# A fused RWKV and quantized feed-forward kernel: backward numerator weighted on GpSimd, a subtraction on ACT, and the image step last

## The chip, the cores and the metric

The kernel runs on one core of one Trainium2 chip. The metric is the device time of one execution in microseconds (us). The engines are TensorE (PE, with PEld for its weight loads), VectorE (DVE), ScalarE (ACT), GpSimd (POOL) and SyncE (SP); each runs its own queue of instructions in order, and they meet in semaphores.

## The reference

Eight images become 16 tokens each by a blockwise cosine transform and a projection; each is joined with 512 text tokens, so there are 8 sequences of T = 528 tokens with 192 channels. On them run a bidirectional WKV attention, a squared-ReLU channel mix with a gate, and a quantized feed-forward network:

```python
def _wkv_scan(w, k, v):
    def step(carry, kv):
        a, b, m = carry
        kt, vt = kv
        mm = jnp.maximum(m + w, kt)
        e1 = jnp.exp(m + w - mm)
        e2 = jnp.exp(kt - mm)
        return ((e1 * a + e2 * vt, e1 * b + e2, mm), (a, b, m))
...
    M = jnp.maximum(jnp.maximum(mf, mb), kk)      # kk = k + u
    ef, eb, ec = jnp.exp(mf - M), jnp.exp(mb - M), jnp.exp(kk - M)
    y = (ef * af + eb * ab + ec * vt) / (ef * bf + eb * bb + ec)
...
    x = x + sr * y @ Wo_a.T
    h = _ln(x, ln2_w, ln2_b)
    kf = jnp.square(jax.nn.relu(h @ Wk_f.T))
    x = x + jax.nn.sigmoid(h @ Wr_f.T) * (kf @ Wv_f.T)
...
    xq = _quant_act(x0, alpha_a1)                  # round(clip(x / a, -8, 7))
    x1 = jnp.einsum('bsd,hd->bsh', xq, wq1) * alpha_w1 * alpha_a1.mean() + b1
    hq = _quant_act(jnp.clip(gelu(x1), -10, 10), alpha_a2)
    x2 = jnp.einsum('bsh,dh->bsd', hq, wq2) * alpha_w2 * alpha_a2.mean() + b2
```

Both the attention part and the feed-forward part are added to the layer-normed input's residual stream.

## The kernel before

There are three stages. The **projection** stage (to about 85 us) makes k, v and r for all tokens.

The **WKV** stage (about 85 to 256 us) lays channels over the 128 partitions and time along the row, in 12 slots (8 sequences of the first 128 channels, and 4 pairs of the last 64). It runs one round for each slot j, written out (`wkv_schedule`). In a round, DVE scans forward and backward: the denominator sums (`sums_b`, L690 and L691), the product of gains and values (`gain_values`, L696), the numerator sums (`sums_a_onward`, L701, `sums_a_back`, L705), then `weighted` (L711), which multiplies both directions' numerator states by their weights `mix`, and the envelope of slot j + 2 (`maxima`, `peaks`, `peaks_2`). Between the two numerator scans stands `finish` of slot j - 1: two products by the inverse of the denominator (L717, L718). POOL makes the differences that ACT exponentiates (`arguments`), weights the denominator states (`weighted`, L433) and the own term (`own`, L416), and divides (`divide`, L438 and L440): y = (den·inverse - 2)·(num·inverse) with the sign turned, one Newton step. ACT runs the Exps (`decays`, `mixes`, `gains`) and `invert` (L1012, L1014). PE makes the arguments of the gains for slot j + 1 in PSUM (`gain_arguments`, L1200 and L1201) and then adds states and own term of slot j (`sums`, L1209): first two pieces for the denominator, then two for the numerator. The gains, numerator states and sums share PSUM; `gain_arguments` of slot j + 1 waits for `finish` of slot j - 1 (`den_scaled`, `y_scaled`).

The **feed-forward** stage (about 256 us to the end) goes over steps: eight texts of four tiles of 128 tokens, and the image step of one tile that holds the image tokens of all eight sequences. `mlp_schedule` lists the order of the steps, and every engine calls `round_of(now, last, then, before)` for each: `now` is the step in the channel mix (`squared_in`, `gated_out`), `last` the step before it, in the quantized network (`turn_x`, `up`, gelu, `scale_hidden`, `round_hidden`, `hidden`, `down`, `scaled_out`), `then` the step after it (attention output, second norm, `turn_z`), `before` the one whose output POOL adds (`finish`). The order is written as

```python
order = [mlp(0, 0, 0), mlp(None)] + [mlp(b, b // 2, b % 2) for b in range(1, B)]
```

with `mlp(None)` the image step: text 0, image, text 1 to text 7. After text 7 nothing is left to run beside it; this end is called the drain below. SP stores a step's output once POOL has added it (`out_ready`), a text as one DMA of 384 KB, the image as eight of 12 KB.

## Time and profile before

| | |
|---|---|
| Time, median of 3 runs | 512.37 us (510.77 to 513.52) |
| The profiled execution: its time, its span | 513.53 us, 511.4 us |
| PE busy | 422.1 us (83%) |
| DVE busy | 388.8 us (76%) |
| POOL busy | 281.2 us (55%) |
| ACT busy | 250.2 us (49%) |

How to read it: the shares are means over three stages with different limits, and say little about any of them. The profile therefore is read by windows of the span first, then by the timeline of one engine within a stage, where an idle time in brackets names the engine and line that ended it. The granted clock of a window is the mean of PE's clock over it, as a share of 2.4 GHz. A busy POOL or PE is a model of the end in part; a start is not.

### The profile page before, as it was taken

The page shows a single profiled execution, that of the slowest core. Times are in us where ns is not written, and L with a number is a line of the kernel's source. Part 1 is how long each engine was busy: PE and PEld are TensorE (multiplying, and loading weights), DVE is VectorE, ACT ScalarE, POOL GpSimd, SP SyncE. Part 2 cuts the span into 40 slices and gives each one's busy share as a digit, 9 for nine tenths or more (in the row PEclk, how much of TensorE's full clock was granted, in tenths as well). Part 3 has the DMA queues.
Part 4 walks back from the last instruction along what each step waited for, and adds up shares of the span by engine and source line. Part 5 has one row for each costly group of instructions (what it writes and reads, how often), then busy time and mean ns, then how long its engine had stood idle before and what let it go on. Part 6 is the DMA issues. An engine that isn't in the chain of part 4 may idle for free.

```text
span 511.4 us, 6817 instructions
## 1 busy us (share of the span) xinstructions
PE 422.1 (83%) x2395; PEld 315.8 (62%) x2395; DVE 388.8 (76%) x805; ACT 250.2 (49%) x373; POOL 281.2 (55%) x282
## 2 busy tenths in 40 slices
PE   5899896688878887877568976999999999999933
PEld 5654344466656665656445844868787878785912
DVE  5779977999999999897264466567887879695652
ACT  1257674533433343341124335657576767676532
POOL 2133522899999998986222153435566464746051
PEclk9999997988988897989757978999999999999976
DMA  8700000000000000000040000000000010001000
GB/s 329 215 0 1 1 2 0 1 0 1 1 0 1 1 0 0 0 1 0 1 163 1 0 1 0 33 7 2 32 2 33 0 32 1 32 1 33 0 32 31
DMA packets 10609, 12.66 MB, mean 25 GB/s; under 512 B 720, under 2 KB 9296, under 8 KB 10576
## 3 DMA queue, kind: packets, MB, share of 16 engines
q1 hardware_dynamic: 9712, 9.77, 5.8%
q10 hardware_dynamic: 864, 2.47, 1.2%
q8 instruction: 19, 0.31, 0.3%
q14 instruction: 14, 0.11, 0.1%
HBM read 8.99 MB, written 3.24 MB: 24 GB/s over the span
## 4 chain that ended last, share of the span: by engine, by line
PE 65%; DVE 18%; issue 8%; ACT 5%; POOL 2%; DMA 1%; ACTq 0%; POOLq 0%; DVEq 0%
PE psum L1138 14%; PE psum L1283 13%; PE psum L1209 9%; PE psum L1200 5%; PE psum L1201 4%; PE psum L1287 3%; PE psum L1322 2%; PE psum L1311 2%; PE psum L1132 2%; PE psum L1312 2%; PE psum L1237 2%; PE psum L1238 2%; DVE psum L696 1%; DVE arena L670 1%; DVE arena L690 1%
## 5 line engine op out<-in xcount | busy, mean ns | idle before, releaser
L1283 PE MATMUL psum<-vf_w,arena 128*128 128x192 f32 x396 | 72.3, 333 | 2.7 <-ACT arena L1045 2.0
L1283 PEld LDWEIGHTS psum<-vf_w,arena 128*128 128x128 f32 x396 | 65.8, 194 | 4.8 <-ACT arena L1045 2.4
L1209 PE MATMUL psum<-arena,id 128*128 128x272 f32 (+1 forms) x240 | 60.9, 403 | 7.7 <-DVE arena L711 7.7
L1200 PE MATMUL psum<-k_all,id 128*128 128x272 f32 (+1 forms) x96 | 39.0, 497 | 29.7 <-DVE arena L717 25.9
L1209 PEld LDWEIGHTS psum<-arena,id 128*128 128x128 f32 x240 | 47.6, 199 | 17.3 <-DVE arena L711 8.5
L1040 ACT ACTIVATE arena<-psum,bias 128x512 f32<-128x512 f32 (+1 forms) x54 | 34.9, 652 | 31.9 <-PE psum L1138 31.9
L1056 ACT ACTIVATE arena<-psum,col,scale 128x512 f32<-128x512 f32 (+1 forms) x54 | 36.0, 745 | 21.9 <-PE psum L1312 21.5
L1200 PEld LDWEIGHTS psum<-k_all,id 128*128 128x128 f32 x96 | 22.5, 245 | 38.2 <-issue 33.8
L471 POOL TENSOR_SCALAR rs<-mv 128x4 f32<-128x4 f32 (+1 forms) x9 | 2.4, 266 | 76.6 <-DVE mv L794 76.6
L421 POOL TENSOR_TENSOR arena<-arena 128x1056 f32<-128x1056 f32 x12 | 23.4, 1948 | 25.3 <-DVE psum L676 25.3
L1138 PE MATMUL psum<-z,kf_w 128*128 128x512 f16 x150 | 35.6, 399 | 1.6 <-ACT z L938 1.6
L1201 PE MATMUL psum<-arena,z 128*128 128x272 f32 (+1 forms) x96 | 36.6, 470 | 0.0
L1005 ACT ACTIVATE psum<-psum 128x1056 f32<-128x1056 f32 x12 | 12.4, 1035 | 49.1 <-PE psum L1201 49.1
L433 POOL TENSOR_TENSOR arena<-arena 128x1056 f32<-128x1056 f32 x12 | 27.0, 2247 | 3.7 <-DVE arena L691 3.7
L856 DVE TENSOR_SCALAR arena<-arena,aq 128x1024 f32<-128x1024 f32 (+1 forms) x27 | 20.2, 766 | 10.7 <-ACT arena L1056 10.7
L486 POOL TENSOR_TENSOR hid<-hid,arena 128x192 f32<-128x192 f32 x33 | 19.7, 624 | 15.1 <-DVE arena L868 15.1
L995 ACT ACTIVATE arena<-arena,rate 128x1056 f32<-128x1056 f32 x12 | 14.1, 1175 | 28.3 <-POOL arena L421 28.3
L1138 PEld LDWEIGHTS psum<-z,kf_w 128*128 128x128 f16 x150 | 15.0, 102 | 20.3 <-ACT arena L1040 3.7
L425 POOL TENSOR_TENSOR arena<-arena 128x1056 f32<-128x1056 f32 x12 | 26.9, 2245 | 0.0
L1201 PEld LDWEIGHTS psum<-arena,z 128*128 128x128 f32 x96 | 23.4, 244 | 5.6
L490 POOL TENSOR_TENSOR arena<-arena 128x512 f32<-128x512 f32 (+1 forms) x18 | 17.1, 967 | 17.7 <-ACT arena L1040 17.7
L393 POOL TENSOR_SCALAR rs<-mv 128x4 f32<-128x4 f32 (+1 forms) x9 | 3.7, 413 | 41.9 <-DVE mv L533 41.9
(177 smaller groups left out, 1134.3 us busy)
## 6 DMA issues: line engine op xcount, KB each, us to landing
hid<-txt SPq DMA_DIRECT2D x8, 384.0 KB, 3.7
out<-hid SPq DMA_DIRECT2D x8, 384.0 KB, 2.6
arena<-kf_src ACTq DMA_DIRECT2D x1, 768.0 KB, 7.0
arena<-w SPq DMA_DIRECT2D x1, 768.0 KB, 6.0
arena<-rows SPq DMA_DIRECT2D x1, 672.0 KB, 4.4
arena<-attn_w ACTq DMA_DIRECT2D x1, 576.0 KB, 4.7
vf_w<-vf_src ACTq DMA_DIRECT2D x1, 576.0 KB, 9.4
arena<-tok_w SPq DMA_DIRECT2D x1, 576.0 KB, 11.2
```

The lines of the kernel that those rows point to most:

```text
L421: nc.gpsimd.tensor_tensor(halves(decay[par]), excl(env[par]), incl(env[par]), ALU.subtract).then_inc(decay_arg, 1)
L425: nc.gpsimd.tensor_tensor(halves(mix[par])[:, 0:2], excl(env[par]), twice(peak[par]), ALU.subtract).then_inc(mix_arg, 1)
L433: nc.gpsimd.tensor_tensor(excl(sbk[par]), halves(mix[par])[:, 0:2], excl(sbk[par]), ALU.mult).then_inc(den_parts, 1)
L486: nc.gpsimd.tensor_tensor(tile(hid, s.tile + q), tile(hid, s.tile + q), y2[:, q], ALU.add).then_inc(out_ready, 1)
L856: V.tensor_scalar(ge[:, g:g + 2, 0:s.nw], ge[:, g:g + 2, 0:s.nw], aq[:, 3:4], aq[:, 4:5], ALU.mult, ALU.min).then_inc(ge_scaled, 1)
L1040: A.activation(kf[:, g, 0:s.nw], bank[4 + g % 2][:, 0:s.nw], ACT.Relu, bias=bias[:, 6 + g:7 + g], scale=1 / WSCALE).then_inc(kf_relu, 1)
L1056: A.activation(ge[:, g, 0:s.nw], bank[UP_BANK[g]][:, 0:s.nw], ACT.Gelu, bias=b1s[:, g:g + 1], scale=scale1[:, g:g + 1]).then_inc(gelu_read ...
L1138: mm = pe.matmul(dst, w[:, ww, cols], zt[:, zz, rhs], start=i == 0, stop=i == 4)
L1200: pe.matmul(gain[par][:, cols], id32[:], slot(k_all, j)[:, at:at + n], start=True, stop=False)
L1201: mm = pe.matmul(gain[par][:, cols], minus_id, env[par][:, cols], start=False, stop=True)
L1209: mm = pe.matmul(gain[par][:, cols], id32[:], part, start=i == 0, stop=i == 2)
L1283: pe.matmul(ps[:, 0:C], kf[:, g, cols], vf_w[:, g], start=g == 0, stop=g == G - 1)
```

## The change

Two edits that don't touch each other.

In the WKV stage, the backward numerator scan writes its result to SBUF (`parts_a`, one column longer) and not back to PSUM, DVE's `weighted` multiplies the forward half only, and POOL multiplies the backward half in place (`weighted_back`), last in its round. PE waits for that with a semaphore of its own (`num_back`) ahead of the numerator's sums. The subtraction of 2 in `divide` leaves POOL and becomes an ACT copy with a bias (`correction`), between `mixes` and `gains`.

In the feed-forward stage the image step moves from the second place to the last. Every engine has its own order for the round in which the image is `now` and text 7 is `last`. Some buffers of the image step differ, so that it does not wait for those of text 7: `hidden_of`, `turned_x`, `down_tiles`. ACT squares all six groups of the image. The image's output is stored by two DMAs of 48 KB, last.

```diff
+        hq_img = kf.rearrange("p g n -> p (g n)")[:, 0:G * P // 2].bitcast(BF16).rearrange("p (g n) -> p g n", g=G)
...
-            order = [mlp(0, 0, 0), mlp(None)] + [mlp(b, b // 2, b % 2) for b in range(1, B)]
+            order = [mlp(b, b // 2, b % 2) for b in range(B)] + [mlp(None)]
...
+            def weighted_back(j, par):
+                pool.wait_ge(sums_a_ready, j + 1)
+                pool.wait_ge(mix_exp, j + 1)
+                nc.gpsimd.tensor_tensor(parts_a[:, T + 1:2 * T + 1], halves(mix[par])[:, 1], parts_a[:, T + 1:2 * T + 1], ALU.mult).then_inc(num_back, 1)
...
             def divide(j):
-                pool.wait_ge(den_scaled, j + 1)
                 pool.wait_ge(y_scaled, j + 1)
-                nc.gpsimd.tensor_scalar(near_one, near_one, 2.0, None, ALU.subtract).then_inc(minus_two, 1)
                 pool.wait_ge(minus_two, j + 1)
...
                 if j:
                     divide(j - 1)
+                weighted_back(j, par)
...
                 g = gain[par][:, B0:B0 + T][:, ::-1]
-                V.tensor_tensor_scan(g, halves(decay[par])[:, 1][:, ::-1], g, 0.0, ALU.mult, ALU.add).then_inc(sums_a_ready, 1)
+                at_least(dve, num_summed, j)
+                V.tensor_tensor_scan(parts_a[:, T:2 * T][:, ::-1], halves(decay[par])[:, 1][:, ::-1], g, 0.0, ALU.mult, ALU.add).then_inc(sums_a_ready, 1)
...
-                V.tensor_tensor(halves(parts_a), halves(mix[par])[:, 0:2], excl(gain[par]), ALU.mult).then_inc(num_parts, 1)
+                V.tensor_tensor(parts_a[:, 0:T], halves(mix[par])[:, 0], gain[par][:, 0:T], ALU.mult).then_inc(num_parts, 1)
...
+            def correction(j):
+                act.wait_ge(den_scaled, j + 1)
+                A.activation(near_one, near_one, ACT.Copy, bias=-2.0).then_inc(minus_two, 1)
...
                 pe.wait_ge(own_num, j + 1)
-                summed(PIECES[2:4], par, halves(parts_a), own_part, num_summed)
+                pe.wait_ge(num_back, j + 1)
+                summed(PIECES[2:4], par, _two(parts_a, 0, T + 1), own_part, num_summed)
...
+            def last_rounds(text, image):
+                quantize_x(text)
+                gate(image, 0)
+                turned(text)
+                residual3(image, 0)
+                statistics3(image, 0)
+                scale_hidden(text, 0)
+                quantize_x(image)
+                scale_hidden(text, 1)
+                turned(image)
+                round_hidden(text, 0)
+                round_hidden(text, 1)
+                scale_hidden(text, 2)
+                round_hidden(text, 2)
+                for pair in range(G // 2):
+                    scale_hidden(image, pair)
+                for pair in range(G // 2):
+                    round_hidden(image, pair)
+                scaled_out(text)
+                scaled_out(image)
```

What this does to the queues, as the built programs have it. First POOL in a WKV round, from the weighting of the denominator states on (the numbers are lines, which moved; a name stands for the buffer's tensor: `arena` is the shared buffer, `k_all` holds y). Before:

```order
L433 TENSOR_TENSOR arena<-arena 128x2x528 [waits sums_b_ready,mix_exp]
L416 TENSOR_TENSOR z<-arena,v_all 128x528 [waits num_summed]
L438 TENSOR_SCALAR arena<-arena 128x528 [waits y_scaled,den_scaled]
L440 TENSOR_TENSOR k_all<-arena 128x528 [waits minus_two]
L421 TENSOR_TENSOR arena<-arena 128x1056 [waits sums_a_ready,peak_step]
```

After:

```order
L446 TENSOR_TENSOR arena<-arena 128x2x528 [waits sums_b_ready,mix_exp]
L428 TENSOR_TENSOR z<-arena,v_all 128x528 [waits num_summed]
L451 TENSOR_TENSOR k_all<-arena 128x528 [waits minus_two,y_scaled]
L424 TENSOR_TENSOR arena<-arena 128x528 [waits mix_exp,sums_a_ready]
L433 TENSOR_TENSOR arena<-arena 128x1056 [waits sums_a_ready,peak_step]
```

The scalar subtraction is gone, and the new product (L424) stands between the division and the next round's first difference.

Second, PE at the end of the program, from the turn of text 7's quantized input on (`turn_x`, `up`, `down`; `q_w` are the quantized weights, `xq` and `hq` lie in `arena`). Before, only text 7 is left:

```order
L1296 MATMUL psum<-idb,arena 128x128 [waits xq_ready,xq_padded]
L1297 MATMUL psum<-idb,arena 128x128
...
L1311 MATMUL psum<-arena,q_w 128x512 [waits gelu_ready,gated,xqt_ready]
L1312 MATMUL psum<-arena,q_w 128x512
...
L1322 MATMUL psum<-q_w,arena 128x192 [waits y2_ready,hq_ready]
L1322 MATMUL psum<-q_w,arena 128x192 x23
```

After, with the image's `gated_out` ahead:

```order
L1337 MATMUL psum<-vf_w,arena 128x192 [waits gated,gelu_ready,kf_ready]
...
L1352 MATMUL psum<-idb,arena 128x128 [waits xq_ready,xq_padded]
...
L1369 MATMUL psum<-arena,q_w 128x512 [waits gelu_ready,gated,xqt_ready]
...
L1352 MATMUL psum<-idb,arena 128x128 [waits y2_ready,xq_ready,xq_padded]
...
L1369 MATMUL psum<-arena,q_w 128x128 [waits gelu_ready,xqt_ready]
...
L1381 MATMUL psum<-q_w,arena 128x192 [waits y2_ready,xqt_ready,hq_ready]
L1381 MATMUL psum<-q_w,arena 128x192 x23
L1381 MATMUL psum<-q_w,arena 128x192 [waits hq_ready]
```

Text 7's turn and `up` now stand behind the image's `gated_out`, and the image's turn and `up` between text 7's `up` and its `down`.

Third, DVE there, from the scaling of text 7's hidden values on. Before:

```order
L856 TENSOR_SCALAR arena<-arena,aq 128x1024 [waits gelu_ready] x2
L861 TENSOR_SCALAR arena<-arena,aq 128x1024 [waits ge_scaled] x2
L856 TENSOR_SCALAR arena<-arena,aq 128x1024 [waits gelu_ready]
L861 TENSOR_SCALAR arena<-arena,aq 128x1024 [waits ge_scaled]
L868 TENSOR_TENSOR arena<-psum,scale 128x384 [waits down_done,out_ready]
```

After:

```order
L877 TENSOR_SCALAR arena<-arena,aq 128x1024 [waits gelu_ready]
L822 TENSOR_SCALAR arena<-hid,mv,rs 128x192 [waits powers3_ready]
L825 TENSOR_SCALAR arena<-arena 128x192 [waits xs_ready]
L828 TENSOR_SCALAR arena<-arena 128x192 [waits xq_turned,xs_clipped]
L877 TENSOR_SCALAR arena<-arena,aq 128x1024 [waits gelu_ready]
L834 COPY arena<-psum 128x2x128 [waits up_done,xq_turned]
L882 TENSOR_SCALAR arena<-arena,aq 128x1024 [waits ge_scaled] x2
...
L882 TENSOR_SCALAR arena<-arena,aq 128x2x128 [waits ge_scaled] x3
L889 TENSOR_TENSOR arena<-psum,scale 128x384 [waits down_done,out_ready]
```

The image's quantizing (L822 to L828) and the copy of its turn (L834) stand within text 7's scaling and rounding, and all of the image's rounding stands ahead of text 7's output (L889).

## Rows read from the trace of the kernel before

**Rows 1.** Windows: WKV, text rounds, drain; busy us (count) PE, PEld, DVE, ACT, POOL; PE clock, DMA
```profile
85.00:245.00 160.00, 126.22 (x480) 101.75 (x481) 149.55 (x154) 59.87 (x70) 137.90 (x82) 0.88 0.00 1
339.00:462.50 123.50, 123.41 (x870) 97.36 (x871) 98.40 (x252) 84.24 (x131) 70.88 (x93) 1.00 0.05 15
485.30:511.40 26.10, 9.23 (x47) 5.65 (x44) 11.14 (x21) 7.40 (x9) 8.99 (x15) 0.70 0.09 31
```

**Rows 2.** Timeline of DVE, WKV: start us, length, line, operation, [idle before <- releaser]
```profile
134.68 0.71 DVE L717 TENSOR_TENSOR arena<-psum,z 128x528 f32<-128x528 f32 x1 [0.47 <-ACT z L1014]
...
147.21 0.69 DVE L717 TENSOR_TENSOR arena<-psum,z 128x528 f32<-128x528 f32 x1
...
149.72 1.25 DVE L711 TENSOR_TENSOR arena<-arena,psum 128x1056 f32<-128x1056 f32 x1
```

**Rows 3.** Windows: the gain arguments of two rounds
```profile
135.54:139.17 3.63, 3.63 (x16) 3.10 (x17) 3.60 (x4) 0.71 (x2) 3.55 (x4) 1.00 0.00 0
199.63:206.26 6.63, 6.63 (x16) 5.22 (x17) 6.46 (x7) 0.00 (x0) 5.79 (x5) 0.54 0.00 0
```

**Rows 4.** Timeline of PE, the same two rounds
```profile
135.54 0.70 PE L1200 MATMUL psum<-k_all,id 128*128 128x272 f32 x2 [2.26 <-DVE arena L717]
...
139.17 3.70 PE L1209 MATMUL psum<-arena,id 128*128 128x272 f32 x16
...
199.63 1.24 PE L1200 MATMUL psum<-k_all,id 128*128 128x272 f32 x2 [3.37 <-DVE arena L717]
```

**Rows 5.** Waits, 105 to 231 us: us in total, times, longest
```profile
DVE arena L717 <- ACT z L1014: 2.7, 6, 0.6
```

**Rows 6.** One line, L717: count, ns min/median/max, first and last start
```profile
L717 DVE TENSOR_TENSOR arena<-psum,z x12: 690/708/708, 108.5 to 251.1; 128x528 f32<-128x528 f32 x12
```

**Rows 7.** Timeline of ACT and POOL, end of WKV
```profile
250.45 0.64 ACT L1014 ACTIVATE z<-z 128x528 f32<-128x528 f32 x1
...
252.61 1.53 POOL L438 TENSOR_SCALAR arena<-arena 128x528 f32<-128x528 f32 x1 [9.62 <-DVE arena L718]
254.22 1.30 POOL L440 TENSOR_TENSOR k_all<-arena 128x528 f32<-128x528 f32 x1
```

**Rows 8.** Timeline of PE, start of the feed-forward stage
```profile
277.52 3.81 PE L1283 MATMUL psum<-vf_w,arena 128*128 128x192 f32 x12 [2.04 <-ACT arena L1045]
...
281.67 2.14 PE L1283 MATMUL psum<-vf_w,arena 128*128 128x192 f32 x12
...
289.09 0.33 PE L1132 MATMUL psum<-id,arena 128*128 128x128 f16 x3
290.12 0.73 PE L1138 MATMUL psum<-kvr_w,kf_w 128*128 128x128 f16 x10 [0.70 <-ACT kvr_w L938]
...
336.65 0.83 PE L1132 MATMUL psum<-id,arena 128*128 128x128 f16 x12
...
339.09 6.65 PE L1138 MATMUL psum<-kvr_w,kf_w 128*128 128x512 f16 x30 [1.11 <-ACT kvr_w L938]
```

**Rows 9.** Timelines: ACT on the image, PE and POOL in the drain
```profile
293.04 0.90 ACT L1045 ACTIVATE arena<-arena 128x128 f32<-128x128 f32 x4
...
325.80 2.21 ACT L1056 ACTIVATE arena<-psum,col,scale 128x128 f32<-128x128 f32 x6 [0.18 <-PE psum L1312]
...
491.39 0.26 PE L1296 MATMUL psum<-idb,arena 128*128 128x128 bf16 x1 [5.91 <-DVE arena L807]
...
502.24 3.99 PE L1322 MATMUL psum<-q_w,arena 128*128 128x192 bf16 x24 [5.00 <-ACT arena L1063]
...
506.98 1.13 POOL L486 TENSOR_TENSOR hid<-hid,arena 128x192 f32<-128x192 f32 x2 [0.73 <-DVE arena L868]
```

**Rows 10.** Timeline of DVE, quantizing the input of texts 0 and 7
```profile
293.57 1.25 DVE L801 TENSOR_SCALAR arena<-hid,mv,rs 128x192 f32<-128x192 f32 x4 [1.66 <-POOL rs L475]
...
295.45 0.83 DVE L807 TENSOR_SCALAR arena<-arena 128x768 bf16<-128x768 f32 x1
...
487.47 2.32 DVE L801 TENSOR_SCALAR arena<-hid,mv,rs 128x192 f32<-128x192 f32 x4 [0.97 <-POOL rs L475]
```

More of the change, by code:

```diff
@@ L494, in round_of @@
                     powers3(last)
-                if before:
+                if now and now.image:
+                    pool.wait_ge(xs_ready, last.before + last.nt)
                     finish(before)
-                if last:
+                elif last and last.image:
+                    add_b2(before)
                     add_b2(last)
-                if now:
-                    for g in POOL_SQUARES:
-                        square(now, g)
-                if then:
-                    powers2(then)
-                    add_x2(then)
-                if last and not (now or then):
-                    finish(last)
+                    finish(before)
+                    finish(last)
+                else:
+                    if before:
+                        finish(before)
+                    if last:
+                        add_b2(last)
+                    if now:
+                        for g in POOL_SQUARES:
+                            square(now, g)
+                    if then:
+                        powers2(then)
+                        add_x2(then)
             pool.wait_ge(constants_ready, 1)
@@ L878, in round_of @@
                     quantize_x(last)
-                if then and short:
-                    residual2(then)
-                if last:
                     turned(last)
@@ L885, in round_of @@
                     prepare_scales()
-                if then and not (first or short):
+                if then and not first:
                     residual2(then)
@@ L1042, in squares @@
             def squares(s):
-                for g in ACT_SQUARES:
+                for g in range(G) if s.image else ACT_SQUARES:
                     act.wait_ge(kf_relu, s.n * G + g + 1)
@@ L1068, in round_of @@
                     squares(now)
+                if now and now.image:
+                    gate(now, 0)
                 if last:
@@ L1071, in round_of @@
                 for q in range(QT):
-                    if now and q < now.nt:
+                    if now and not now.image:
                         gate(now, q)
@@ L1302, in up @@
                 for g in range(G):
-                    if g == 0:
-                        at_least(pe, gated, s.before + s.nt)
+                    if s.image:
+                        pe.wait_ge(gelu_ready, s.n * G - G + g + 1)
+                    elif g == 0:
+                        at_least(pe, gated, (now if now and now.image else s).before + (now if now and now.image else s).nt)
                         at_least(pe, gelu_ready, s.n * G)
@@ L1317, in down @@
                 pe.wait_ge(hq_ready, s.n * (G // 2) + G // 2)
-                if not then:
-                    at_least(pe, y2_ready, s.before)
+                if not then and not s.image:
+                    pe.wait_ge(xqt_ready, s.n + 2)
+                    pe.wait_ge(y2_ready, s.before)
                 for q in range(s.nt):
                     for g in range(G):
-                        mm = pe.matmul(tile_pair(q // 2)[:, q % 2], hq[:, g, q * P:(q + 1) * P], q2_w[:, g], start=g == 0, stop=g == G - 1)
+                        mm = pe.matmul(down_tiles(s, q // 2)[:, q % 2], hidden_of(s)[:, g, q * P:(q + 1) * P], q2_w[:, g], start=g == 0, stop=g == G - 1)
                     mm.then_inc(down_done, 1)
             def round_of(now, last, then, before):
-                short = now and now.image
                 if now:
                     squared_in(now)
-                if then and short:
-                    attention_out(then)
+                if now and now.image:
+                    gated_out(now, last)
+                    for s, beside in ((last, now), (now, None)):
+                        turn_x(s)
+                        up(s, beside)
+                    for s in (last, now):
+                        down(s, None)
+                    return
+                if last and last.image:
+                    return
                 if last:
                     turn_x(last)
-                if then and (now or last) and not short:
+                if then and (now or last):
                     attention_out(then)
```

62 lines of the change are left out of this document (38 added, 24 removed).

## The prediction

> **What bounds the kernel now.** I first cut the span into stretches [rows 1], because the two edits lie in different ones. From 85 to 245 us (the WKV rounds) DVE is busy 149.55 of 160 us, POOL 137.90, PE 126.22 and ACT only 59.87. From 339 to 462.5 us (five text rounds of the feed-forward stage) PE is busy 123.41 of 123.50 us at a granted clock of 1.00: nothing there can become shorter unless PE work goes away. After 485.3 us (the drain of the last text step) PE is busy only 9.23 of 26.10 us: room for work of another step.
>
> Then the WKV rounds by one instruction a round, the first product of `finish` on DVE (L717) [rows 2]. From 134.68 to 147.21 us a round takes 12.53 us, and DVE does not wait at its end; that is DVE's own queue. At the end of six other rounds between 105 and 231 us DVE waited for the inverse from ACT, 0.6 us at most [rows 5]. So two loops are nearly equal. The other loop runs from L717 through PE's gain arguments, PE's sums, ACT's inverse and back to L717. Its length depends on PE's clock [rows 3, 4]: the gain arguments take 3.63 us (135.54 to 139.17) at a granted clock of 1.00, which is 2.4 GHz, and 6.63 us (199.63 to 206.26) at 0.54, which is nearly all at the level of 1.2 GHz. PE had idled 2.26 us before the fast ones and 3.37 before the slow ones. Over the whole stage the twelve L717 [rows 6] lie between 108.5 and 251.1 us, 13.0 us a round.
>
> Last, the order of PE's groups in the feed-forward stage [rows 8]: the five full text rounds take 24.7 us each (123.50 by five [rows 1]). But from the image step's turn at 289.09, where text 0's round ends, to the start of text 2 at 339.09 are 50.0 us, 25.3 more than a text round. Part of that is the image's own work, part is PE waiting: little is queued beside a step of one tile.
>
> **WKV, part by part.** DVE's weighting (L711) is one product of 1056 columns, 1.25 us; now it has 528, and a DVE product of that size with one operand in PSUM takes 0.71 (L717) [rows 2]. DVE's round falls by 0.55, to 12.0. POOL loses the subtraction, 1.53, and gains a product of 528 columns, the size of its L440, 1.30 [rows 7]: 0.23 less a round. ACT gains a copy of 528 columns; the nearest row is its Exp of that size, 0.64 [rows 7], and ACT idles most of the stage [rows 1]. What waits behind that copy is the Exp of the next gains, which waits for PE's gain arguments anyway; these start after the same `den_scaled`, so the copy is over first. The scan that now writes to SBUF keeps its price, as both kinds of scan on DVE take about the same.
>
> The new wait is PE's for `num_back`. POOL's weighting stands last in its round, behind the division. POOL's round is some 11.4 us of work (137.90 over twelve rounds, less the 0.23), and it begins about 0.7 us ahead of DVE's first scan, since two DVE operations follow the one that releases it: `num_back` comes about 10.7 us after that scan. PE wants it later: four DVE operations of about 1.25 up to L717 (4.9), 0.86 to the gain arguments, 3.63 for these, and twelve of the sixteen first matmuls of the sums, which take 3.70 (2.7) [rows 4]: 12.1. Margin 1.4 us, more when PE is slow: cost 0.
>
> What the 0.55 brings: in the first round and in the last one PE's sums start right after the weighting, which is 1.1 together. In the ten between, only those that DVE bounds gain. Three or four of ten did not wait for ACT [rows 5], about 1.8; a shorter idle of PE before the next gain arguments (2.8 in place of 3.37) should also keep the higher clock somewhat more often, and a round that PE bounds gains nothing. I take **2.5**, with ends 0 (PE's loop takes all rounds) and 6 (every round falls by 0.55).
>
> At the end of the stage POOL's subtraction and division are in series, 252.61 to 255.52 [rows 7], and everything after waits for the last `y_ready`. The subtraction now runs on ACT from the end of DVE's first product, beside the second, so the division can start right after that one: **1.6** less. One rule speaks against the move: the Trainium skill, "GPSIMD Engine Reference", 4.1 Engine selection, wants elementwise products on VectorE, as GpSimd is about twice as slow with two inputs. The trace agrees (1.30 against 0.71 for 528 columns); by that rule a round would pay 0.6 more for the product, 7 us in twelve if POOL bounded them, and the sum below would be 17. By the rows POOL bounds none of them, and the sum keeps 24.3.
>
> **The image step, part by part.** Round 0 now prepares text 1 and not the image. Its `attention_out` on PE is longer than the image's (eight products of 128 rows for four of 64), but PE idled 2.04 us there, before `gated_out` at 277.52 [rows 8], and that covers it. That idle made the first tile of `gated_out` take 4.15 us (277.52 to 281.67) against 2.47 for the others; with PE kept busy I expect most of the difference back: **1.0** (0 to 1.7). After the turn at 289.09, text 1 needs ACT's copies: between a text turn at 336.65 and the next start at 339.09 are 2.44 us, so text 1 starts at 291.5 and text 2, if PE bounds that round too, 24.69 later at 316.2. It was 339.09: **22.9** less. What has to be ready by then is the quantized text 0: in the old round DVE had it at 296.3 [rows 10], and PE now asks for it 6.6 us after 291.5, at 298.1.
>
> The image then runs in the drain. I lay it on the old times there. PE ends `down` of text 6 at 485.5. The image's first matmul stood at 290.12 and its four squares ended at 293.94 [rows 8, 9]; with six on ACT that is 4.3 us, so `gated_out` of the image starts at 489.8 and takes 2.5 to 4.2 us by the clock; I take 3.6: 493.4. Only then may PE turn text 7, which it did at 491.39 [rows 9]: 2.0 late. DVE's quantizing of text 7 is no longer the limit. Then DVE must, between scaling and rounding text 7, quantize and copy the image: 1.1 more, so `down` of text 7 starts 3.1 late, at 505.3 for 502.24 [rows 9]. ACT's gelus for the image (2.21 us [rows 9]) come after the last `hidden` of text 7, about 507.4, and DVE scales and rounds them until 508.75 before it takes the output of text 7. Two pairs of POOL's adds (1.13 us each [rows 9]) then end at 511.6. As the image's scaled output goes into the same buffer, it waits for them: 0.4 on DVE, 0.6 on POOL, end 512.7 where 508.11 was. With a second small DMA that is **4.8** more in the drain, from 3.0 (full clock, nothing of DVE in the way) to 7.5 (low clock in both `gated_out` and `up`, and DVE slowed).
>
> A row on that last word: four DVE `quantize_x` passes take 1.25 us alone at 293.57, and 2.32 at 487.47, where POOL adds into `hid` [rows 10]. The new order holds POOL's adds back until these passes are done, but the image's own pass meets others. The Trainium skill, "SBUF — State Buffer", Who interferes with whom, says why: `tensor_scalar` can take the port pair that it shares with GpSimd, and the second one waits. By it the held-back adds would shorten the drain's start by 1.07 us, and the sum would be 25.4; my sum has none of that, since by the steps above PE is the later one there.
>
> **The sum.** 22.9 + 1.0 + 1.6 + 1.1 + 2.5 - 4.8 = 24.3 us. The profiled execution took 513.53 us (span 511.4), so 489.2; it is 1.2 above the median of 512.37, from which the same sum gives 488.1. I say **488.5 us**.
>
> **Rivals.** (a) The drain swallows the image: its chain from the quantizing on (by the pieces above some 3 us to the end of `up`, gelus 2.2, rounding 2, `down` and output 2) lies behind text 7 and not beside it; with text 7's own delay of 3.1 the drain grows by 12 us and not 4.8. Against: PE is idle most of that stretch [rows 1]. Time 496. (b) The WKV saving is off the path, since PE's loop takes every round: 0 for 2.5, time 491. For it: six of ten rounds ended with DVE waiting for ACT [rows 5]. (c) DVE bounds every round and PE stays at its full clock: 6 for 2.5, time 485. (d) **Slower**: POOL's weighting, last in its queue, becomes what PE waits for. It decides once `num_back` comes over 1.4 us later than I laid out; from 3.6 us on, 2.2 us in each of 11 rounds, all of the gain is eaten; at 3.9 us the time is 516. Against: POOL's round is 0.23 shorter than it was, and the new product would have to take 4.8 us and not 1.30. (e) The change does not do what it says, as text 1's round starves as the image's did: PE waits some 5 us there for text 0's data, time 494. Against: the quantized text 0 is ready 1.7 us before PE asks.
>
> **How the numbers follow.** The forecast, with its neighbours (b) and (c), holds 0.82: the terms at their ends give 24.3 + 3.5 + 1.8 + 0.7 = 30 us less (482) and 24.3 - 2.5 - 2.7 - 1.0 = 18 less (494). (a) has 0.08, (e) 0.06, (d) 0.02, and 0.02 is for something unseen that gives no change. The range reaches to (a) and (e): 481.5 to 496.5. A measurement of this kernel can tell about 0.5%, 2.6 us, from no change. Faster by more: 0.96; within: 0.02; slower: 0.02.
>
> **What would show it.** In the profile after: L717's successor once in 12.0 to 13.1 us, with DVE waiting for ACT in more rounds than before and PE never waiting for POOL; the last division right behind DVE's second product; text rounds 24.7 us apart from text 1 on, with no image turn among them; PE's turn of text 7 after `gated_out` of the image, some 2 us later than before against the end of `down` of text 6; and some 31 us, not 26, from there to the end. A text 1 round well over 25 us, or POOL as the releaser of PE's sums, would prove me wrong.

## The result and the profile after

The kernel after takes 486.40 us in the median of four runs (486.09 to 486.68); the kernel before, 512.88 us in four runs beside them. The ratio is 0.949, with a 95% interval of 0.946 to 0.952. That is 26.5 us less; 488.5 us was predicted, with a range of 481.5 to 496.5. The two profiled executions differ by 27.2 us: 513.53 and 486.36 us, spans 511.4 and 484.2.

The windows of after, for the stretches that answer to [rows 1]: ten WKV rounds with what lies around them, five text rounds, the drain with the image in it.

```profile
85.00:235.00 150.00, 121.35 (x471) 98.02 (x470) 139.89 (x140) 65.09 (x81) 132.12 (x81) 0.90 0.00 1
306.70:430.10 123.40, 123.14 (x867) 97.37 (x870) 99.65 (x253) 84.13 (x130) 71.79 (x95) 1.00 0.05 17
453.00:484.20 31.20, 15.69 (x114) 12.36 (x113) 15.63 (x35) 13.85 (x31) 11.67 (x20) 0.79 0.09 29
```

The text rounds are as full as before, 24.7 us each at a granted clock of 1.00. The drain is 5.1 us longer, and PE is busy 15.69 us in it and not 9.23: the image's work is there now.

PE in after, from the end of the WKV stage to text 2 (timeline), answers to [rows 8]; its first line is the start of text 0's round:

```profile
257.38 9.35 PE L1191 MATMUL psum<-z,kf_w 128*128 128x512 f16 x30 [1.60 <-ACT z L981]
...
269.58 2.22 PE L1337 MATMUL psum<-vf_w,arena 128*128 128x192 f32 x12 [0.25 <-ACT arena L1096]
...
279.55 0.83 PE L1185 MATMUL psum<-id,arena 128*128 128x128 f16 x12
281.99 6.65 PE L1191 MATMUL psum<-kvr_w,kf_w 128*128 128x512 f16 x30 [1.60 <-ACT kvr_w L981]
...
306.68 3.62 PE L1191 MATMUL psum<-z,kf_w 128*128 128x512 f16 x16
```

The same start in the kernel before:

```profile
265.58 9.09 PE L1138 MATMUL psum<-z,kf_w 128*128 128x512 f16 x30 [1.60 <-ACT z L938]
```

From the turn at 279.55, where text 0's round ends, to the start of text 2 at 306.68 are 27.13 us. They were 50.00 (289.09 to 339.09 [rows 8]).

The WKV stage by its finish products on DVE (timeline; L738 is what L717 was [rows 2]). First the kernel before: the first, the eleventh and the last of the twelve:

```profile
108.51 0.71 DVE L717 TENSOR_TENSOR arena<-psum,z 128x528 f32<-128x528 f32 x1
...
238.59 0.71 DVE L717 TENSOR_TENSOR arena<-psum,z 128x528 f32<-128x528 f32 x1 [0.59 <-ACT z L1014]
...
251.12 0.71 DVE L717 TENSOR_TENSOR arena<-psum,z 128x528 f32<-128x528 f32 x1 [6.11 <-ACT z L1014]
```

Then the kernel after, with the last division on POOL:

```profile
107.38 0.71 DVE L738 TENSOR_TENSOR arena<-psum,z 128x528 f32<-128x528 f32 x1
...
120.46 0.71 DVE L738 TENSOR_TENSOR arena<-psum,z 128x528 f32<-128x528 f32 x1 [0.59 <-ACT z L1061]
...
132.43 0.69 DVE L738 TENSOR_TENSOR arena<-psum,z 128x528 f32<-128x528 f32 x1
...
145.44 0.71 DVE L738 TENSOR_TENSOR arena<-psum,z 128x528 f32<-128x528 f32 x1 [0.59 <-ACT z L1061]
...
234.19 0.71 DVE L738 TENSOR_TENSOR arena<-psum,z 128x528 f32<-128x528 f32 x1 [0.59 <-ACT z L1061]
...
244.48 0.71 DVE L738 TENSOR_TENSOR arena<-psum,z 128x528 f32<-128x528 f32 x1 [4.42 <-ACT z L1061]
...
246.01 1.29 POOL L451 TENSOR_TENSOR k_all<-arena 128x528 f32<-128x528 f32 x1 [7.72 <-ACT arena L1038]
```

A round that ends without a wait now takes 11.97 us (120.46 to 132.43) and one that ends with a wait for ACT 13.0 (132.43 to 145.44). The waits of the stretch 105 to 231 us, as [rows 5] (us in total, times, longest), have more such rounds than before and no wait of PE for POOL:

```profile
POOL arena L433 <- DVE psum L696: 11.5, 9, 1.6
DVE arena L738 <- ACT z L1061: 4.1, 7, 0.6
```

### The profile page after: what moved, and what is told of

Same layout as the page of the kernel before. It is cut to its first block, busy times and chain, and to the rows that moved or that the text cites. A ratio compares the mean times of both kernels' runs of the same rounds, so it can differ in the third digit from the quotient of the medians.

```text
span 484.2 us, 6803 instructions
## 1 busy us (share of the span) xinstructions
PE 412.4 (85%) x2387; PEld 311.1 (64%) x2395; DVE 384.5 (79%) x806; ACT 256.2 (53%) x387; POOL 276.4 (57%) x280
## 4 chain that ended last, share of the span: by engine, by line
PE 70%; DVE 15%; ACT 6%; issue 6%; POOL 1%; DMA 1%; ACTq 0%; POOLq 0%; DVEq 0%
PE psum L1191 16%; PE psum L1337 14%; PE psum L1262 10%; PE psum L1253 5%; PE psum L1254 5%; PE psum L1381 3%; PE psum L1341 3%; PE psum L1185 2%; PE psum L1370 2%; PE psum L1291 2%; PE psum L1292 2%; PE psum L1369 2%; DVE arena L738 1%; ACT z L1061 1%; ACT z L1059 1%
## 5 line engine op out<-in xcount | busy, mean ns | idle before, releaser
L1262 PE MATMUL psum<-arena,id 128*128 128x272 f32 (+1 forms) x240 | 59.2, 394 | 7.0 <-POOL arena L446 5.0
L1253 PE MATMUL psum<-k_all,id 128*128 128x272 f32 (+1 forms) x96 | 37.5, 480 | 27.5 <-DVE arena L738 23.7
L1262 PEld LDWEIGHTS psum<-arena,id 128*128 128x128 f32 x240 | 46.4, 194 | 16.1 <-DVE arena L732 7.7
L1191 PE MATMUL psum<-z,kf_w 128*128 128x512 f16 (+1 forms) x150 | 31.4, 369 | 2.0 <-ACT z L981 1.6
L446 POOL TENSOR_TENSOR arena<-arena 128x1056 f32<-128x1056 f32 x12 | 26.9, 2241 | 3.4 <-DVE arena L711 3.4
L1191 PE MATMUL psum<-kvr_w,kf_w 128*128 128x512 f16 x120 | 26.6, 379 | 1.6 <-ACT kvr_w L981 1.6
L1114 ACT ACTIVATE arena<-arena 128x1024 bf16<-128x1024 f32 (+1 forms) x27 | 25.4, 977 | 3.0 <-DVE arena L882 3.0
L1191 PE MATMUL psum<-z,kvr_w 128*128 128x512 f16 (+3 forms) x145 | 25.3, 326 | 1.8 <-ACT z L981 1.7
L975 ACT ACTIVATE arena<-z 128x768 f16<-128x768 f32 (+1 forms) x18 | 14.2, 791 | 22.1 <-DVE z L621 22.1
```

The source lines that it names most:

```text
L446: nc.gpsimd.tensor_tensor(excl(sbk[par]), halves(mix[par])[:, 0:2], excl(sbk[par]), ALU.mult).then_inc(den_parts, 1)
L1114: A.activation(hidden_of(s)[:, g:g + 2, 0:s.nw], ge[:, g:g + 2, 0:s.nw], ACT.Copy, bias=-MAGIC).then_inc(hq_ready, 1)
L1191: mm = pe.matmul(dst, w[:, ww, cols], zt[:, zz, rhs], start=i == 0, stop=i == 4)
L1253: pe.matmul(gain[par][:, cols], id32[:], slot(k_all, j)[:, at:at + n], start=True, stop=False)
L1262: mm = pe.matmul(gain[par][:, cols], id32[:], part, start=i == 0, stop=i == 2)
```

## The experiments

All times are medians, beside the kernel before on the same chip (512.43, 512.46 and 511.95 us in the three groups of runs). A ratio stands with its 95% interval.

**Each half alone.** wkv_only is the kernel before with both WKV edits and the image still second; image_only is the kernel before with only the image moved.

```
wkv_only:    order = [mlp(0, 0, 0), mlp(None)] + [...]      (as before)
             + weighted_back, + correction, parts_a one column longer
image_only:  order = [mlp(b, b // 2, b % 2) for b in range(B)] + [mlp(None)]
             (WKV stage as before)
```

> Both WKV edits, the image step second as before. If the two edits are independent, as I hold, the time falls by what the trace of the change shows up to the last division, some 6 to 8 us: 505 to 507. The rival, that most of the gain in the WKV rounds is a chance of PE's clock in the profiled execution, expects 2 to 4 us: 509 to 511.

> The image step last, the WKV stage as before. My terms for it are 22.9 less at the start, 1.0 less in round 0, 4.8 more in the drain: 19 us less, 494. The rival that the two edits help each other (a feed-forward stage that starts earlier meets another clock) expects a sum with the first kernel that misses the whole change's 26.5 us by over 2 us.

wkv_only took 506.16 us, ratio 0.9865 (0.982 to 0.991), and image_only 493.98 us, ratio 0.964 (0.960 to 0.968). That is 6.3 and 18.5 us less; together 24.7, and the whole has 26.5. The intervals are some 2 us wide to each side, so the halves add up as far as these runs can tell. The sum of the prediction has 5.2 us for the WKV half and 19.1 for the image half (22.9 + 1.0 - 4.8): both lie within the intervals.

**Each WKV edit alone.** weight_only moves the weighting to POOL and leaves the subtraction there; correct_only moves only the subtraction to ACT.

```
weight_only:   + weighted_back(j, par)                 on POOL
                 tensor_scalar(near_one, ..., 2.0, subtract)   stays on POOL
correct_only:  - tensor_scalar(near_one, ..., 2.0, subtract)   on POOL
               + correction(j)                         on ACT
```

> Only the backward weighting on POOL; the subtraction stays on POOL, too, so POOL's round grows by 1.3 us to some 12.9. By my theory DVE's shorter round brings 3 to 5 us (508 to 510) if POOL bounds nothing; the rival, that POOL with both jobs now is the longest queue, expects no gain or a loss: 512 to 515, with PE's sums released by POOL.

> Only the subtraction on ACT. My theory gives the 1.6 us at the end of the WKV stage and nothing in the rounds: 511. A rival in which POOL's queue bounds some rounds expects more, 3 us or over: 509 or less.

weight_only took 511.76 us, ratio 0.9993 (0.997 to 1.002): no gain that can be measured. Its window 105 to 231 us, and two lines of its waits in the same stretch:

```profile
105.00:231.00 126.00, 99.37 (x387) 78.54 (x386) 116.27 (x117) 49.51 (x59) 125.17 (x78) 0.92 0.00 1
```

```profile
DVE arena L727 <- ACT z L1024: 6.1, 8, 1.1
PE psum L1219 <- POOL arena L418: 4.0, 3, 1.5
```

POOL is busy 125.17 of 126 us, and PE's sums wait for POOL's product (L418), up to 1.5 us. This is rival (d) in small: with the subtraction still in its queue, POOL is the longest queue of the stage. The shorter DVE round then brings nothing, and not the 3 to 5 us of my theory.

correct_only took 509.25 us, ratio 0.994 (0.992 to 0.996), 3.2 us less, twice the 1.6 expected. Its timeline has the last division, and PE's first gate tile of the feed-forward stage:

```profile
251.91 1.30 POOL L438 TENSOR_TENSOR k_all<-arena 128x528 f32<-128x528 f32 x1 [11.23 <-ACT arena L993]
```

```profile
274.09 2.22 PE L1289 MATMUL psum<-vf_w,arena 128*128 128x192 f32 x12 [2.04 <-ACT arena L1051]
```

Its first finish product of the last round starts at 250.38, so the division ends 2.83 us behind it; before it was 4.4 (251.1 [rows 6] to 254.22 + 1.30 [rows 7]). That is the 1.6. The rest is as large as what the first gate tile saved: 2.22 us for these twelve matmuls, 3.81 before, after the same idle of 2.04 us [rows 8]. That the edit causes this second part was not shown. The time alone would fit the rival, a queue of POOL that bounds some rounds (3 us or over); the trace does not, since the ten rounds between the first and the eleventh finish product take 130.02 us, and 130.08 before.

**How much later POOL's product may come.** pool_late1 and pool_late2 are the kernel after with one and two products of 528 columns ahead of `weighted_back`; their results are unused.

```
+ for i in range(n):      # n = 1, 2
+     nc.gpsimd.tensor_tensor(unused[:, i * T:i * T + T], halves(mix[par])[:, 1], slot(v_all, j), ALU.mult)
  weighted_back(j, par)
```

> The changed kernel with one more product of 528 columns on POOL ahead of the backward weighting, its result unused. POOL's round grows by 1.3 us to some 12.6 and num_back comes 1.3 us later; I had laid out a margin of 1.4. My theory: POOL then is about as long as the other two loops, and 0 to 4 us are lost, 486 to 490. The rival, that POOL has plenty of slack in the rounds that PE bounds, expects under 1 us; the opposite one, that PE already waits for POOL, expects 1.3 in each of 11 rounds, 500.

> Two more products on POOL there, 2.6 us. POOL's round would be 13.9 us: by its queue some 1 us a round over the 12.7 that the changed kernel shows, 498; by the margin alone (1.4 us, then 1.2 lost in each round where PE's clock is full) 492 to 498. If POOL's weighting were far from being needed, under 2 us: 488.

pool_late1 took 487.31 us, ratio 0.954 (0.950 to 0.959); pool_late2 503.42 us, ratio 0.983 (0.981 to 0.985). In each, a window of nearly ten and nine rounds, and a line of the waits from 105 to 231 us:

```profile
107.00:236.00 129.00, 103.45 (x407) 82.75 (x408) 124.37 (x119) 54.52 (x70) 127.62 (x80) 0.92 0.00 1
```

```profile
PE psum L1265 <- POOL arena L427: 4.0, 4, 1.2
```

```profile
109.00:236.00 127.00, 95.97 (x360) 74.71 (x360) 114.54 (x109) 50.02 (x64) 127.00 (x81) 0.91 0.00 0
```

```profile
PE psum L1265 <- POOL arena L427: 10.8, 8, 2.5
```

One product more, 1.34 us in the mean, fills POOL to 127.62 of 129 us and makes a round 0.25 us longer: ten rounds take 129.3 us against 126.8. The second leaves POOL no idle time at all, and ten rounds take 143.6, a further 1.43 us a round; with 503.42 us this run missed the 492 to 498 that I had expected.

What these two runs show is the room in POOL's queue: in the kernel after it is idle for 16.3 of 126 us (105 to 231 us), some 1.6 us a round. They don't measure the margin of 1.4 us that the prediction laid out between POOL's product and PE's use of it. That one is read from the trace of the kernel after, here for one round:

```profile
123.97 1.30 POOL L424 TENSOR_TENSOR arena<-arena 128x528 f32<-128x528 f32 x1
...
124.96 3.69 PE L1262 MATMUL psum<-arena,id 128*128 128x272 f32 x16
```

Twelve of the sixteen matmuls belong to the denominator, so PE comes to the product at 127.63, 2.35 us after it is ready. Over the twelve rounds this distance is 1.9 to 4.0 us.

**The clock of PE in the WKV rounds.** after_fill and before_fill are the two kernels with ten matmuls of 232 columns behind the sums of each of the first ten rounds, into columns of PSUM that nothing reads. DVE's second finish product waits for them.

```
+ spare = flat[:, 2836:3068] if par else flat[:, 1300:1532]
+ for _ in range(10):
+     mm = pe.matmul(spare, id16[:], kf_w[:, 0, 0:232], start=True, stop=True)
+ mm.then_inc(kept, 1)
```

> The changed kernel, with ten matmuls of 232 columns into unused PSUM columns after the sums of slots 0 to 9, where PE idles; nothing reads them. My theory is that PE's clock decides the WKV rounds that DVE does not: with PE busy in that gap all rounds come down to DVE's own 12.0 us, 121 us from the first product of finish to the eleventh in place of 126.8, and the time to 480. The rival, that PE's loop is long for another reason (the semaphores and ACT), expects no change or a loss, as the added matmuls take 1 to 2 us of PE a round: 486 to 490.

> The same matmuls in the kernel before. My theory expects rounds of 12.5 us, DVE's queue with the whole weighting on it: 125.5 us where 130.1 stood, 508 in all; and so, against the kernel with both, 0.55 us a round for the halved weighting, as I had priced it. The rival expects 512 or more.

after_fill took 476.88 us, ratio 0.931 (0.928 to 0.934), 9.5 us less than the kernel after by the medians and 3 less than the 480 expected; before_fill 508.34 us, ratio 0.991 (0.987 to 0.995), 4 us less than the kernel before. The ten executions of before_fill spread from 503.81 to 510.80 us, with mean granted clocks of 0.941 and 0.931 at the two ends; the one that was profiled, with 504.15 us, is among the shortest, so its trace shows the fill at its best. Windows of ten rounds, after_fill and then before_fill:

```profile
107.00:228.00 121.00, 103.37 (x515) 86.80 (x513) 118.70 (x122) 56.10 (x71) 111.19 (x70) 1.00 0.00 1
```

```profile
107.00:232.00 125.00, 104.76 (x498) 87.48 (x499) 120.76 (x119) 50.11 (x60) 114.09 (x69) 0.97 0.00 1
```

The timeline of before_fill on DVE, with a round that ends with a wait for ACT:

```profile
144.76 0.69 DVE L718 TENSOR_TENSOR arena<-psum,z 128x528 f32<-128x528 f32 x1
...
157.83 0.71 DVE L718 TENSOR_TENSOR arena<-psum,z 128x528 f32<-128x528 f32 x1 [0.46 <-ACT z L1017]
```

And the timeline of after_fill, DVE and PE:

```profile
120.32 0.69 DVE L739 TENSOR_TENSOR arena<-psum,z 128x528 f32<-128x528 f32 x1
...
132.26 0.69 DVE L739 TENSOR_TENSOR arena<-psum,z 128x528 f32<-128x528 f32 x1
...
142.08 1.16 PE L1286 MATMUL psum<-kf_w,id 128*128 128x232 f16 x10
...
145.05 0.70 PE L1256 MATMUL psum<-k_all,id 128*128 128x272 f32 x2 [1.82 <-DVE arena L739]
```

The granted clock is 1.00, so PE stays at 2.4 GHz, and nine of the ten rounds take 11.94 to 11.98 us, and all ten end without a wait for ACT: DVE bounds them. Ten rounds take 118.99 us (108.34 to 227.33) where the kernel after takes 126.81. In before_fill they take 125.12, and in the kernel before 130.08. Of the 9.6 us between the spans of after and after_fill 7.8 lie here and 1.6 in the drain, where the image's gate matmuls got the higher clock. With the fills the two kernels are 6.13 us apart in these ten rounds, without them 3.27. Not all of the 6.13 is the DVE edit: in before_fill the clock was 0.97, and two of its rounds take 13.1 us and end with a wait for ACT. Where neither kernel waits, a round takes 12.50 to 12.53 us in before_fill and 11.94 to 11.98 in after_fill: 0.56 us a round, 0.55 said.

**The drain.** Three edits of the kernel after, each with six runs. b2_early moves POOL's bias additions of text 7 ahead; adds_first takes away the wait that puts POOL's last adds of text 6 behind DVE's quantize passes; drain_fill puts five unused matmuls ahead of the image's gate matmuls.

```
b2_early:    + add_b2(last)      right behind finish(before), for text 7
             - add_b2(before)    a round later
adds_first:  - pool.wait_ge(xs_ready, last.before + last.nt)
drain_fill:  + for _ in range(5):
             +     pe.matmul(bank[0][:, 0:400], id16[:], kf_w[:, 0, 0:400], start=True, stop=True)
```

> The changed kernel with one move: POOL adds the feed-forward bias to text tile 7's rows right after the finish of text tile 6, so that its five additions (3.27 us for x5 at 465.31) no longer lie beside DVE's work on the image tile. In the trace of after, four DVE operations there were longer than their like in before: L877 1.14 and 1.07 us, L825 and L828 0.53 us. Theory (POOL's additions slow DVE on the path of the drain): about 1.2 us of the drain's 31.1 us go, time 485 us (484.5 to 486). Rival (PE's work on text tile 7 covers them, or the additions only slow other DVE work): 486.4 us as the changed kernel, within 0.5.

> The changed kernel without its wait that puts POOL's finish of text tile 6 behind DVE's four quantize passes of the image tile: POOL adds beside DVE again, as in the kernel before. The quantize passes (L822 x4, 1.25 us in after) should take about 2.3 us again, as in before. By the sum of the prediction PE comes later there than DVE, so no change of the time: 486.4 us, within 0.5. By the rival that those passes end the wait on the drain's path: 1.0 us more, 487.4 us.

> The changed kernel with five matmuls of 400 columns more on PE, just ahead of the image tile's gate matmuls, where PE stood idle for 1.65 us; they go into a bank that nothing reads then, and their results are unused. Theory (what PE does ahead of the gate matmuls sets the clock that they get): the image tile's gate matmuls take 2.2 to 2.5 us for x8 where they took 3.90, about 1.5 us less in all, time 485 us (484.3 to 486). Rival (the chain through ACT and DVE bounds the drain, or five matmuls are too little to change the clock): 486.4 us within 0.5, or up to 1 us more if they delay the gate matmuls.

They took 484.51 us (483.01 to 486.08), 486.16 (484.06 to 486.99) and 485.29 (484.32 to 486.47): ratios 0.9473, 0.9492 and 0.9484, each within 0.003. By the times none can be told from the kernel after. The traces say more. First the kernel after in the drain, PE, DVE and POOL (timeline), which answers to [rows 9] and [rows 10]:

```profile
453.07 0.72 PE L1191 MATMUL psum<-z,kf_w 128*128 128x128 f16 x10
...
457.32 3.90 PE L1337 MATMUL psum<-vf_w,arena 128*128 128x192 f32 x12 [1.65 <-ACT arena L1096]
...
461.55 0.22 PE L1352 MATMUL psum<-idb,arena 128*128 128x128 bf16 x1
...
473.31 4.95 PE L1381 MATMUL psum<-q_w,arena 128*128 128x192 bf16 x30 [3.08 <-ACT arena L1114]
```

```profile
455.06 1.25 DVE L822 TENSOR_SCALAR arena<-hid,mv,rs 128x192 f32<-128x192 f32 x4 [0.98 <-POOL rs L487]
...
465.31 1.14 DVE L877 TENSOR_SCALAR arena<-arena,aq 128x1024 f32<-128x1024 f32 x1 [1.36 <-ACT arena L1107]
...
468.06 1.07 DVE L877 TENSOR_SCALAR arena<-arena,aq 128x1024 f32<-128x1024 f32 x1
```

```profile
465.31 3.27 POOL L492 TENSOR_TENSOR hid<-hid,b2s 128x192 f32<-128x192 f32 x5
```

In b2_early the additions are out of the way, and the same DVE lines read:

```profile
463.69 0.81 DVE L877 TENSOR_SCALAR arena<-arena,aq 128x1024 f32<-128x1024 f32 x1 [1.29 <-ACT arena L1107]
...
465.57 0.80 DVE L877 TENSOR_SCALAR arena<-arena,aq 128x1024 f32<-128x1024 f32 x1
```

From the first gelu of text 7 on ACT to the end of DVE's rounding are 8.33 us in after, 7.20 in b2_early and 6.78 in the kernel before. So of the 1.55 us that this stretch grew, 1.13 came from POOL's additions and 0.42 from the image's passes. The theory holds in the trace, about the size that was expected; the rest of this run's shorter span is PE's clock (below).

In adds_first the quantize passes are slow again, and the image's gate matmuls start as they did:

```profile
454.77 2.32 DVE L821 TENSOR_SCALAR arena<-hid,mv,rs 128x192 f32<-128x192 f32 x4 [0.98 <-POOL rs L487]
```

```profile
457.03 3.90 PE L1336 MATMUL psum<-vf_w,arena 128*128 128x192 f32 x12 [1.65 <-ACT arena L1095]
```

From the image's first matmul to its gate matmuls are 4.25 us in both (452.78 and 453.07 to these starts), and the time is the same. Slower passes with no effect on the end: the sum of the prediction, not the rival.

In drain_fill the gate matmuls took 2.22 us, as expected, but in b2_early they did so too, with no added matmuls and the same idle of 1.65 us ahead. First drain_fill, then b2_early:

```profile
455.72 1.01 PE L1389 MATMUL psum<-kf_w,id 128*128 128x400 f16 x5
457.53 2.22 PE L1337 MATMUL psum<-vf_w,arena 128*128 128x192 f32 x12 [0.80 <-ACT arena L1096]
```

```profile
457.39 2.22 PE L1337 MATMUL psum<-vf_w,arena 128*128 128x192 f32 x12 [1.65 <-ACT arena L1096]
```

after_fill and both pool_late kernels have 2.22 there as well, and image_only (3.79) and adds_first (3.90) have not. So the added matmuls were not shown to do anything.

**All together.** best has the ten matmuls in each WKV round, the five in the drain and POOL's additions moved.

> The changed kernel with three additions together: ten unused matmuls of 232 columns behind the sums of the first ten WKV rounds (alone 476.9 us), the five unused matmuls ahead of the image tile's gate matmuls, and POOL's bias additions of text tile 7 moved ahead. If each gain stands by itself: 476.9 - 1.5 - 1.2 = 474.2 us (473 to 476). If the two edits in the drain give nothing: 476.9 us.

It took 474.31 us (473.71 to 475.42), ratio 0.927 (0.925 to 0.929), as the sum expected, and less than any other kernel here. The profiled executions of after_fill and best are 2.1 us apart. Of these 1.2 lie in the drain (29.52 to 28.32 us from the image's first matmul to the end), as in b2_early, and none at the five matmuls, whose place had the higher clock in both. The other 0.9 lies ahead of the drain, where the two do the same. So the 1.5 us that the sum gave to the five matmuls is not there, and the agreement with 474.2 is in part luck.

## Why the prediction was right

The time came out 2.1 us below the forecast and well within its range. The large terms, the image's gain and its price in the drain, were right in size and mechanism; the WKV terms were right in mechanism, and their sizes in part by luck, as shown below. The sum was 24.3 us. The terms, each read from the two profiled executions:

| Step | said | found | from |
|---|---|---|---|
| image leaves the second place | 22.9 | 22.9 | 50.00 to 27.13 us from text 0's turn to text 2 |
| round 0 | 1.0 | 1.3 | 265.58 to 289.09 was 23.5; 257.38 to 279.55 is 22.2 |
| division at the end of WKV | 1.6 | 1.6 | 4.4 to 2.8 us behind the last first product |
| first and last WKV round | 1.1 | 3.4 | see below |
| ten middle WKV rounds | 2.5 | 3.3 | 130.08 to 126.81 us |
| drain | -4.8 | -5.1 | 26.10 to 31.20 us, windows from 485.3 and 453.0 |

The found terms add up to 27.4; the text rounds between are some 0.2 us longer, which gives the 27.2 of the spans.

**The image.** Text 1 starts 2.44 us behind the turn, as read from a text turn before, and its round takes 24.69 us. It does not starve; rival (e) is out. image_only has the image half by itself, with 18.5 us for 19.1.

**The drain.** Its price was right, and most of its steps too. The image's gate matmuls start 4.25 us after its first matmul (4.3 said) and are followed by the turn of text 7 after 4.23 (3.6 said, 2.5 to 4.2 by the clock). `down` of text 7 starts 3.3 us later than before against the end of `down` of text 6 (3.1 said). One step had a wrong reason: the 1.1 us that I gave to DVE's passes for the image are mostly POOL's bias additions beside them, 1.13 of 1.55, as b2_early shows; I had put no price on these additions. Rival (a), a drain that swallows the image, is out: 12 us more were its price.

The traces agree with what the Trainium skill, "SBUF — State Buffer", Who interferes with whom, says of `tensor_scalar` and GpSimd, that one can hold up the other: 1.25 us against 2.32 for the same four passes, 0.81 against 1.14 for L877. Taken as a price on the path, that rule would have given the held-back adds 1.07 us, as the prediction worked out; adds_first shows that they are worth nothing there, since PE is the later one. Where the same effect did lie on the path, with POOL's additions a little later, I had not priced it.

**The WKV rounds.** The mechanism was as described: a round that DVE bounds falls to 11.97 us (12.0 said), more rounds end with a wait for ACT (seven, and six before), and PE never waits for POOL. The ten middle rounds gave 3.3 us, between (b) with 0 and (c) with 6. The fills show why it is not more: where neither kernel waits, the edit is worth 0.56 us a round, the price that (c) put on every round, but in eight of the ten the loop through PE ends the round (the seven, and the tenth, which lies outside that window), and it takes up to 13.1 us as before. The lengths of the ten rounds, from one finish product to the next, in us:

| Round | 1 | 2 | 3 | 4 | 5 | 6 | 7 | 8 | 9 | 10 |
|---|---|---|---|---|---|---|---|---|---|---|
| before | 13.1 | 13.1 | 12.5 | 12.9 | 13.1 | 13.1 | 12.5 | 14.4 | 12.5 | 12.9 |
| after | 13.1 | 12.0 | 13.0 | 13.1 | 13.1 | 12.0 | 13.0 | 13.1 | 13.1 | 11.4 |

So the 3.3 is not made up as I had it. Three or four rounds were to gain 0.55; only two reach DVE's 12.0 us. Most of the rest is two single places: the round of 14.4 us, whose gain arguments ran at a granted clock of 0.54 [rows 3], has no like in the kernel after, and the tenth, which ends with the same wait of 0.59 us in both, is 1.5 shorter. In b2_early, with the same WKV code, the tenth takes 13.1 and the ten together 128.6; wkv_only, adds_first and drain_fill have 126.7 to 126.8, image_only and correct_only 130.0 to 130.2. The sum of 3.3 is thus more than the chance of one execution, but that it came near to 2.5 is in part luck.

The cost of 0 for POOL's product was right, and the margin behind it too small: 1.4 us laid out, 1.9 to 4.0 found. POOL's round is shorter than I had it, 109.72 us in 126 or some 11.0 a round; 137.90 over twelve rounds, less 0.23, is 11.3 and not 11.4.

**The mis-sized term** is the first and last round, 1.1 said and 3.4 found. The last round fell from 12.5 to 10.3 us, of which 0.55 is the shorter weighting; the other 1.7 is PE's sums at the higher clock. The timelines of PE in the kernel before, image_only and the kernel after:

```profile
242.43 5.49 PE L1209 MATMUL psum<-arena,id 128*128 128x272 f32 x16 [2.64 <-DVE arena L711]
```

```profile
242.36 3.80 PE L1246 MATMUL psum<-arena,id 128*128 128x272 f32 x16 [2.64 <-DVE arena L724]
```

```profile
237.47 3.80 PE L1262 MATMUL psum<-arena,id 128*128 128x272 f32 x16 [2.08 <-DVE arena L732]
```

image_only has the same 1.7 us with no WKV edit and after the same idle of 2.64 us, and weight_only, with the shorter idle of 2.08, took 5.49. So this gain can't be put down to the edit. At the other end, the first finish product comes 1.1 us earlier than before, but 1.0 of that lies ahead of the first weighting, where nothing was changed. From there to the product the first round takes 9.86 us for 10.01: the 0.55 is hardly found, as PE's first sums now wait for POOL's denominator states (L446) and not for DVE's weighting. Of the 3.4, then, the edit accounts for some 0.7, and the 1.1 said was too much for it; the other 2.7 can't be put down to it. That the time lies nearer to (c)'s 485 than to my 488.5 comes from this term, and not from the ten rounds on which (c) rests.

The same caution holds for round 0's term, which came out right. I tied the slow first gate tile to the idle of 2.04 us ahead of it. With the image second and that same idle, the tile's twelve matmuls took 3.81 us in the kernel before and 3.90 in wkv_only, but 2.22 in weight_only, correct_only and before_fill. In all nine traces with the image last, with 0.25 us of idle there, it took 2.22. The idle alone does not decide; that its removal helped fits these traces and is not proved by them.

**What I said of POOL.** "Two edits that don't touch each other" holds for the WKV half against the image half. Within the WKV half it would have been wrong: the weighting pays only as the subtraction leaves POOL. I had both facts (0.23 us less for POOL in a round, margin 1.4) and did not say that the first pays for the second. The Trainium skill, "GPSIMD Engine Reference", 4.1 Engine selection, which wants such products on VectorE, is borne out by weight_only, where POOL is full and nothing is gained; in the kernel after the product costs POOL 1.34 us in the mean for the 0.56 that it saves on DVE, and it pays since POOL had more room than DVE (from 105 to 231 us POOL is busy 109.72 of 126 us, DVE 117.28).

## What to carry to other kernels

A step that starves where it stands is best put beside another step's waits: its price there is what it adds to the queues of the engines on that chain, not its own length, and here 22.9 us became 5.1. Moving work from a bounding engine to a slower one is worth what the bounding engine loses, as long as the slower one stays below the new round; make the room on it in the same change, and find out how much is left by adding work ahead of the moved instruction. Where a loop through PE nearly equals the bounding queue, ask what PE's clock does with the time that you free: here unused matmuls in PE's idle time were worth more (7.8 us in ten rounds of the kernel after) than the arithmetic that was moved (6.3 in the whole stage, of which some is the clock's). In the kernel before they gave 4 us in the median, and not in every execution alike.

## What the runs showed of the hardware

**PE's clock is not set by the idle directly ahead alone.** The same matmuls after the same idle came out at either level, 2.4 or 1.2 GHz: the sums of the last WKV round 3.80 or 5.49 us after 2.64 us, the first gate tile 2.22 or 3.81 after 2.04, the image's gate matmuls 2.22 or 3.90 after 1.65. Each such place is worth 1.6 to 1.7 us, so two profiled executions can differ by several microseconds that no edit made; image_only's executions took 491.88 to 494.42 us, before_fill's 503.81 to 510.80. What sets the level in such a place was not found.

**Added work on PE raised the clock in the WKV rounds.** Ten unused matmuls a round, 1.16 us, took the granted clock from 0.91 (kernel after, 105 to 231 us) to 1.00, and each round got 0.78 us shorter in the mean, although PE had more to do.

**POOL's additions slow single DVE instructions, not all.** Beside them L877 went from 0.81 to 1.14 us and the four quantize passes from 1.25 to 2.32. Beside other adds of POOL (L478, 321.49 to 324.63 us in the kernel after) the same L877 took 0.82, as alone. Whether this costs time depended only on whether DVE ended the wait there.
